# Expert weights for the block steps: float32 rows loaded and cast by the indirect loads, with no bfloat16 copy in memory

## The chip, the cores and the metric

One Trainium2 chip. The same program runs on 8 cores, each on one sequence of the batch. The time is the device time of the slowest core, in microseconds.

## What is computed

Each core has x of 2048 x 1024 (float32). The expert part works on the 2048 tokens with 8 experts, 2 for each token, and one shared expert.

```
def reference(x, w1, w2, v, w_router, wg, wu, wd, wg_s, wu_s, wd_s):
    x = x + layernorm(local_attention(layernorm(x)))   # 16 neighbours, tanh(proj+q) @ v scores
    x = x + layernorm(moe(layernorm(x)))
def moe(x):                                            # H = 1024, I = 1408, E = 8, K = 2
    cw = normalised top-2 of softmax(x @ w_router.T)
    g, u = x @ wg[e], x @ wu[e]
    y = sum over e of cw[e] * ((silu(g) * u) @ wd[e])
    return y + (silu(x @ wg_s) * (x @ wu_s)) @ wd_s
```

## The kernel before

Attention comes first, then the shared expert on all tokens while the router runs beside it, then 39 block steps of the routed experts, then the mix of the results and the last norm. A step takes 128 gathered tokens through one expert; even steps walk the blocks from the front and load into weight buffer 0, odd steps walk from the back and load into buffer 1, and a step's loads write only where the expert changes (the index is out of bounds otherwise). A set of weights is 128 rows of 33,792 elements in four pieces (gate and up in pieces 0 to 2, down in piece 3). The first set of each buffer and the shared set are cast straight from the float32 inputs into the buffers; the sets of the other loads are first cast in memory to bfloat16, mostly during attention, and the steps' indirect loads read those copies. All of these transfers are issued by GpSimd in one program order, and piece q for step s+2 is issued when step s has done with piece q.

Of the kernel before, what the change touches and what calls it, by code (L numbers as in the profile page):

```python
# [9 lines left out]
BF16 = mybir.dt.bfloat16  # L10
# [7 lines left out]
T, H, I, E = 2048, 1024, 1408, 8  # L18
# [8 lines left out]
PIECE = [8192, 8192, 6144, 11264]  # L27
# [3 lines left out]
NP = len(PIECE)  # L31
# [3 lines left out]

EORDER = [1, 6, 2, 5, 3, 4, 7, 0]
R_LAST, R_FIRST, R_SHARED = 6, 7, 8
NCAST = 6


K_LAST = 16


N0 = NSP * IC
# [31 lines left out]
    "v_var", "s_sqrt", "v_aff", "s_xn", "v_warm", "v_win", "s_q", "v_p",  # L76
    "t_win", "t_q", "t_p", "v_arg", "s_tanh", "t_sc", "v_scf", "t_sct", "v_sct",
    "v_nmx", "s_exp", "v_ub", "t_utr", "v_wtb", "t_band", "v_bev", "s_z", "v_x2", "st_x2",
    "cv_0", "cv_1", "cv_2", "cv_3", "cv_4", "cv_5_0", "cv_5_1", "cv_5_2", "cv_5_3", "cv_6",
    
    "ld_s0", "ld_s1", "ld_s2", "ld_s3", "ld_e0", "ld_e1", "ld_e2", "ld_e3",
    "v_var3", "s_sqrt3", "v_aff3", "s_xm", "t_xt", "v_xe", "t_lg", "v_lgm", "s_rexp", "v_oh",
    "t_rk", "v_pos", "st_xm0", "st_xm1", "st_xm2", "st_xm3", "st_xm4", "st_xm5", "v_tab", "v_xs0", "ld_iota", "v_ohc", "t_lst", "v_lst", "t_sel", "v_idx",
# [20 lines left out]
def build_program():  # L104
    nc = bass.Bass("TRN2", target_bir_lowering=False)
# [11 lines left out]
    d_id = nc.dram_tensor("ident", [128, 128], F32, kind="ExternalInput").ap()  # L117
    d_ones = nc.dram_tensor("ones", [128, 128], F32, kind="ExternalInput").ap()
    d_out = nc.dram_tensor("out", [T, H], F32, kind="ExternalOutput").ap()
    d_wb = [nc.dram_tensor(f"wb{q}", [(NCAST + 1) * 128, PIECE[q]], BF16, kind="Internal").ap()  # L120
            for q in range(NP)]
    d_x2 = nc.dram_tensor("x2_d", [T, H], F32, kind="Internal").ap()
    d_xm = nc.dram_tensor("xm_d", [T, H], BF16, kind="Internal").ap()
    d_ysh = nc.dram_tensor("ysh_d", [M0 * 128, H], F32, kind="Internal").ap()
# [2 lines left out]
    with ExitStack() as ctx:  # L127
        en = ctx.enter_context
        S = {n: en(nc.semaphore(n)) for n in SEMS}
# [116 lines left out]
        def buf_of(s):  # L246
            return s % 2 if s < NJ - 1 else 1
# [85 lines left out]
        def gpsimd_program(e):  # L333
            e.dma_start(out=idb[:], in_=d_id).then_inc(S["ld_const"], 16)
            e.dma_start(out=onesb[:], in_=d_ones).then_inc(S["ld_const"], 16)
            e.dma_start(out=trib[:], in_=d_tri).then_inc(S["ld_const"], 16)
            e.dma_start(out=vsp[:], in_=d_vsp.rearrange("(c p) j -> p c j", p=128)).then_inc(
                S["ld_const"], 16)
            e.dma_start(out=band[:], in_=d_band).then_inc(S["ld_const"], 16)
            e.dma_start(out=wrt[:], in_=d_wrt.rearrange("(c p) j -> p c j", p=128)).then_inc(  # L340
                S["ld_const"], 16)
            e.dma_start(out=w1s[:], in_=d_w1.rearrange("(c p) j -> p c j", p=128)).then_inc(
                S["ld_w"], 16)
            e.dma_start(out=w2s[:], in_=d_w2.rearrange("(c p) j -> p c j", p=128)).then_inc(
                S["ld_w"], 16)

            def cast(row, q):
                sem = f"cv_{row}" if row < NCAST - 1 else f"cv_{row}_{q}"
                rows = slice(row * 128, (row + 1) * 128)
                e.dma_start(out=d_wb[q][rows, :].rearrange("p (c j) -> (p c) j", j=1024),  # L350
                            in_=d_wp[q][rows, :].rearrange("p (c j) -> (p c) j", j=1024),
                            max_dma_last_dim=4096).then_inc(S[sem], 16)

            def cast_last(k):

                q, r0 = k // 4, R_LAST * 128 + k % 4 * 32
                e.dma_start(out=d_wb[q][r0:r0 + 32, :].rearrange("p (c j) -> (p c) j", j=1024),
                            in_=d_wp[q][r0:r0 + 32, :].rearrange("p (c j) -> (p c) j", j=1024),
                            max_dma_last_dim=4096).then_inc(S["cv_6"], 16)

            def cast_in(b, row, q, sem):

                e.dma_start(out=wbuf[b][:, PBASE[q]:PBASE[q] + PIECE[q]].rearrange(  # L363
                                "p (c j) -> p c j", j=1024),
                            in_=d_wp[q][row * 128:(row + 1) * 128, :].rearrange(
                                "p (c j) -> p c j", j=1024)).then_inc(S[sem], 16)

            for row in range(NCAST - 2):
                for q in range(NP):
                    cast(row, q)  # L370
            cast(NCAST - 2, 0)

            bc_xs, bc_eo = [e.to_reg(n - 1) for n in (T, NJ * 128)]
            bc_w = {n: e.to_reg(n * 128 - 1) for n in (2, 4, NCAST, NCAST + 1)}

            def gather(j):
                e.indirect_dma_start(
                    out=xs[j % 3][:], out_offset=None, in_=d_xm,
                    in_offset=bass.IndirectOffsetOnAxis(ap=idxx[:, block_of(j):block_of(j) + 1], axis=0),
                    bounds_check=bc_xs, oob_is_err=False).then_inc(S[f"ld_xs{j % 3}"], 16)  # L380

            def load(s, q):

                b, i = buf_of(s), s // 2
                n = 2 * i if i <= 3 else NCAST if i < K_LAST else NCAST + 1
                if q == 0 and s % 2 == 0 and i <= 3:
                    for row in range(n - 2, min(n, NCAST - 1)):
                        e.wait_ge(S[f"cv_{row}"], 16 * NP)  # L390
                if s in (6, 7):
                    e.wait_ge(S[f"cv_{NCAST - 1}_{q}"], 16)
                if s == 2 * K_LAST and q == 0:
                    e.wait_ge(S["cv_6"], 16 * 4 * NP)
                e.indirect_dma_start(  # L395
                    out=wbuf[b][:, PBASE[q]:PBASE[q] + PIECE[q]], out_offset=None,
                    in_=d_wb[q][0:n * 128, :],
                    in_offset=bass.IndirectOffsetOnAxis(
                        ap=idxw[:, block_of(s):block_of(s) + 1], axis=0),
                    bounds_check=bc_w[n], oob_is_err=False).then_inc(S[f"lw{q}_{b}"], 16)  # L400

            e.wait_ge(S["t_q"], NSP * HC)
            e.wait_ge(S["t_p"], NSP * HC)
            e.wait_ge(S["t_band"], 10)
            for q in (0, 2):
                cast_in(1, R_SHARED, q, f"ld_s{q}")
            for q in (1, 2, 3):
                cast(NCAST - 2, q)  # L410
            attention_over(e)
            e.wait_ge(S["s_z"], TT)
            for q in (1, 3):
                cast_in(1, R_SHARED, q, f"ld_s{q}")
            cast(NCAST - 1, 0)
            e.wait_ge(S["s_xm"], TT)
            e.wait_ge(S["st_x2"], 16 * TT)
            for q in range(NP):
                cast_in(0, R_FIRST, q, f"ld_e{q}")
            for q in range(1, NP):  # L420
                cast(NCAST - 1, q)
            e.wait_ge(S["t_u"], IC)
            e.wait_ge(S["t_lg"], 1)
            for i in range(3):
                r = e.memset(xs[i][:], 0.0)
            r.then_inc(S["v_xs0"], 1)
            e.wait_ge(S["v_idx"], 1)
            e.wait_ge(S["v_xs0"], 1)
            for i in range(XR):
                e.wait_ge(S[f"st_xm{i}"], 16 * xm_uses(i))  # L430
            for j in range(3):
                gather(j)

            for q in range(3):
                e.wait_ge(S["t_u"], N0 - IC + min(4 * q + 4, IC))
                cast_in(1, R_LAST, q, f"lw{q}_1")
            e.wait_ge(S["t_o"], 2 * M0)
            cast_in(1, R_LAST, 3, "lw3_1")
            e.wait_ge(S["v_tab"], 1)
            for s in range(NJ):  # L440
                nxt = next_of(s)
                if s + 3 < NJ:
                    e.wait_ge(S["t_xs"], s + 1)
                    gather(s + 3)
                if 8 <= s < 8 + 4 * NP:
                    cast_last(s - 8)
                for q in (0, 1, 3, 2):
                    if q == 3:
                        if s and next_of(s - 1) is not None:
                            e.wait_ge(S["t_o"], 2 * (M0 + s))  # L450
                            load(next_of(s - 1), 3)
                    elif nxt is not None:
                        e.wait_ge(S["t_u"], N0 + 3 * s + q + 1)
                        load(nxt, q)
            e.wait_ge(S["st_y0"], 16 * ((M1 + 1) // 2))
            e.wait_ge(S["st_y1"], 16 * (M1 // 2))
            for f in range(TT):
                if f >= 4:
                    e.wait_ge(S["v_ya"], f - 3)
                for k, buf in enumerate((eo1, eo2)):  # L460
                    e.indirect_dma_start(
                        out=buf[f % 4][:], out_offset=None, in_=d_eo,
                        in_offset=bass.IndirectOffsetOnAxis(
                            ap=sloti[k][:, f:f + 1], axis=0),
                        bounds_check=bc_eo, oob_is_err=False).then_inc(
                        S[f"ld_g{f % 4}"], 16)
# [1126 lines left out]
```

## Time and profile before

| | before |
|---|---|
| time, median of 3 (lowest to highest) | 1539.87 us (1537.39 to 1548.69) |
| profiled execution: its own time | 1549.99 us |
| profiled execution: span of the slowest core | 1548.5 us |
| spans of the 8 cores | 1506.0 to 1548.5 us |
| TensorE busy | 1185.7 us, 77% of the span |
| VectorE, ScalarE busy | 643.8 us, 519.7 us |
| GpSimd's DMA queue | 176.72 MB, 63.5% of 16 engines' span |

The profile is of the slowest core; the bytes of a DMA are those that it writes. A granted clock of 1.00 is full speed. The 40 slices of the page (38.7 us each), in tenths of busy time:

```profile
PE   0577888697643279889999999997999899998000
DVE  4148588687866252621112222221222122221688
ACT  1147978778843143111111112111111111111112
PEclk9799999898865689999999999998999999999555
DMA  9999999999999977996482473499369611956894
GB/s 248 138 106 108 111 111 104 138 108 143 125 151 145 176 128 160 165 151 96 96 187 64 150 280 88 107 308 245 81 112 307 231 47 55 343 195 249 296 324 161
```

Attention fills slices 1 to 12, the shared expert about 13 to 20, the steps 21 to 36, and the mix the rest.

### The profile page before, as it was taken

Reading aid. Unit: us, or ns where it says so; the run is one execution under the profiler, and the core shown is the slowest. Engines: PE = TensorE matmul, PEld = TensorE weight load, DVE = VectorE, ACT = ScalarE, POOL = GpSimd, SP = SyncE. Lnnn points to the kernel's source line nnn. Section 1 sums busy time; section 2 is a strip of 40 time slices with the busy share of each in tenths; the row PEclk is TensorE's granted clock in tenths of the full one; section 3 lists DMA queues with packets and bytes.
Section 4 is the critical chain, followed back from the end, with each engine's and each line's share of the span. In section 5 each row is a group of like instructions: output and inputs, shape, how many; then the busy total and the mean of one; then the engine's idle time right before and its main releaser. Section 6 shows DMA issues by size and latency. Waiting matters only on the chain.

```text
span 1548.5 us, 19049 instructions; the slowest of 8 cores (1506.0 to 1548.5 us)
## 1 busy us (share of the span) xinstructions
PE 1185.7 (77%) x6405; PEld 552.2 (36%) x6405; DVE 643.8 (42%) x1252; ACT 519.7 (34%) x568; POOL 263.0 (17%) x286
## 2 busy tenths in 40 slices
PE   0577888697643279889999999997999899998000
PEld 0232333232211134334445555553554455554000
DVE  4148588687866252621112222221222122221688
ACT  1147978778843143111111112111111111111112
POOL 3000000000000001000013333332333233320430
PEclk9799999898865689999999999998999999999555
DMA  9999999999999977996482473499369611956894
GB/s 248 138 106 108 111 111 104 138 108 143 125 151 145 176 128 160 165 151 96 96 187 64 150 280 88 107 308 245 81 112 307 231 47 55 343 195 249 296 324 161
DMA packets 87789, 253.13 MB, mean 163 GB/s; under 512 B 25103, under 2 KB 25487, under 8 KB 82576
## 3 DMA queue, kind: packets, MB, share of 16 engines
q0 software_dynamic: 65712, 176.72, 63.5%
q1 hardware_dynamic: 19680, 71.00, 12.8%
q10 hardware_dynamic: 2304, 4.20, 0.8%
q8 instruction: 55, 0.90, 0.2%
q14 instruction: 38, 0.31, 0.1%
HBM read 554.30 MB, written 110.36 MB: 429 GB/s over the span
## 4 chain that ended last, share of the span: by engine, by line
PE 60%; DVE 10%; DMA 9%; ACT 7%; issue 5%; DVEq 4%; another core or an unknown queue 3%; POOL 0%; ACTq 0%; POOLq 0%; SPq 0%
PE po L746 12%; PE pg L716 11%; PE pu L722 11%; DMA wbuf<-wb,idxw 5%; ACT arg L821 4%; PE pg L665 4%; PE psc L516 4%; PE po L684 4%; PE pu L672 4%; PE pq L489 3%; PE pq L500 2%; DMA wrtb<-wrt 2%; DVE arg L982 2%; DMA ysh_d<-yo 1%
## 5 line engine op out<-in xcount | busy, mean ns | idle before, releaser
L821 ACT ACTIVATE arg<-arg 128x2048 bf16<-128x2048 bf16 x128 | 237.5, 1900 | 46.1 <-DVE arg L982 45.9
L879 ACT ACTIVATE sg<-pg 128x512 bf16<-128x512 f32 x161 | 92.0, 572 | 432.6 <-PE pg L716 289.9
L395 POOL DMA_INDIRECT wbuf<-wb,idxw x148 | 146.9, 993 | 413.1 <-PE pu L722 225.0
L716 PE MATMUL pg<-wbuf,xT 128*128 128x512 bf16 (+1 forms) x936 | 206.1, 363 | 6.3 <-DMA wbuf<-wb,idxw 5.0
L746 PE MATMUL po<-wbuf,hT 128*128 128x512 bf16 x858 | 199.1, 389 | 14.9 <-DMA wbuf<-wb,idxw 14.9
L516 PE MATMUL psc<-arg,vspb 128*16 128x512 bf16 x512 | 147.5, 419 | 75.4 <-ACT arg L821 74.9
L722 PE MATMUL pu<-wbuf,xT 128*128 128x512 bf16 (+1 forms) x936 | 204.5, 361 | 0.0
L1398 DVE TENSOR_TENSOR hb<-sg,pu 128x512 bf16<-128x512 bf16 (+1 forms) x117 | 75.3, 643 | 295.6 <-PE pu L722 295.6
L982 DVE TENSOR_TENSOR arg<-pjw,qw 128x2048 bf16<-128x2048 bf16 x128 | 154.6, 1223 | 47.1 <-PE psc L516 43.6
L886 ACT ACTIVATE yo<-po 128x512 f32<-128x512 f32 x110 | 65.4, 597 | 300.5 <-PE po L746 227.8
L746 PEld LDWEIGHTS po<-wbuf,hT 128*128 128x128 bf16 x858 | 85.5, 100 | 122.5 <-issue 26.4
L722 PEld LDWEIGHTS pu<-wbuf,xT 128*128 128x128 bf16 x936 | 91.7, 98 | 94.0 <-issue 0.5
L1407 DVE COPY hT<-pth 128x512 bf16<-128x512 bf16 (+1 forms) x117 | 46.5, 398 | 183.3 <-PE pth L735 183.3
L665 PE MATMUL pg<-xmfm,wbuf 128*128 128x512 bf16 x352 | 88.0, 395 | 36.3 <-DMA wbuf<-wp 35.2
L716 PEld LDWEIGHTS pg<-wbuf,xT 128*128 128x128 bf16 x936 | 86.9, 98 | 78.4 <-issue 8.5
L363 POOL DMA_DIRECT2D wbuf<-wp x12 | 6.5, 546 | 542.1 <-PE pB L547 241.0
L516 PEld LDWEIGHTS psc<-arg,vspb 128*16 128x16 bf16 x512 | 39.7, 93 | 158.8 <-issue 130.0
L1398 DVE TENSOR_TENSOR hsh<-sg,pu 128x512 bf16<-128x512 bf16 x44 | 30.2, 687 | 143.6 <-PE pu L672 134.2
L672 PE MATMUL pu<-xmfm,wbuf 128*128 128x512 bf16 x352 | 85.0, 385 | 2.9 <-DVE hsh L1398 2.9
L684 PE MATMUL po<-wbuf,hsh 128*128 128x512 bf16 x352 | 80.2, 388 | 7.7 <-DVE hsh L1398 3.9
L489 PE MATMUL pq<-xnw,w1s 128*128 128x512 bf16 x256 | 67.3, 410 | 12.5 <-DMA w2s<-w 12.5
L665 PEld LDWEIGHTS pg<-xmfm,wbuf 128*128 128x128 bf16 x352 | 34.7, 100 | 78.6 <-issue 41.7
(186 smaller groups left out, 1052.5 us busy)
## 6 DMA issues: line engine op xcount, KB each, us to landing
wb<-wp POOLq DMA_DIRECT2D x12, 2048.0 KB, 169.4
eo_d<-yo SPq DMA_DIRECT2D x39, 512.0 KB, 2.9
wb<-wp POOLq DMA_DIRECT2D x6, 2816.0 KB, 186.2
wbuf<-wp POOLq DMA_DIRECT2D x6, 2048.0 KB, 23.8
wb<-wp POOLq DMA_DIRECT2D x6, 1536.0 KB, 158.6
wbuf<-wp POOLq DMA_DIRECT2D x3, 2816.0 KB, 56.8
x<-x SPq DMA_DIRECT2D x4, 2048.0 KB, 22.7
x_d<-x SPq DMA_DIRECT2D x16, 512.0 KB, 16.3
```

Source lines behind the costliest of these rows:

```text
L395: e.indirect_dma_start(out=wbuf[b][:, PBASE[q]:PBASE[q] + PIECE[q]], out_offset=None, in_=d_wb[q][0:n * 128, :], in_offset=bass.IndirectOf ...
L489: r = e.matmul(pq[0][:, 0:512], w1s[:, k * H + c * 128: k * H + (c + 1) * 128], xnw[:, k * XW: k * XW + 512], start=(k == 0), stop=(k == H ...
L516: r = e.matmul(psc[0:16, 0:512], vsp[:, c * 31 + 15 - k: c * 31 + 31 - k], arg[n % NARG][:, ci * 512:(ci + 1) * 512], start=(i == 0 and ci ...
L665: r = e.matmul(pg[n % 2][:, 0:512], wb[:, o:o + 128], xmfm[g][:, k * 512:(k + 1) * 512], start=(k == 0), stop=(k == HC - 1))
L672: r = e.matmul(pu[n % 2][:, 0:512], wb[:, o:o + 128], xmfm[g][:, k * 512:(k + 1) * 512], start=(k == 0), stop=(k == HC - 1))
L684: r = e.matmul(po[hh][:, 0:512], hsh[:, ic * 512 + j * 128: ic * 512 + (j + 1) * 128], wb[:, DBASE + ic * H + hh * 512: DBASE + ic * H + h ...
L716: r = e.matmul(pg[n % 2][:, 0:w], xT[j % 2][:, k * 128:(k + 1) * 128], wbuf[buf_of(j)][:, o:o + w], start=(k == 0), stop=(k == HC - 1))
L722: r = e.matmul(pu[n % 2][:, 0:w], xT[j % 2][:, k * 128:(k + 1) * 128], wbuf[buf_of(j)][:, o:o + w], start=(k == 0), stop=(k == HC - 1))
L746: r = e.matmul(po[hh][:, 0:512], hT[j % 2][:, ic * 128:(ic + 1) * 128], wbuf[buf_of(j)][:, o:o + 512], start=(ic == 0), stop=(ic == IC - 1))
L821: e.activation(arg[n % NARG][:], arg[n % NARG][:], AF.Tanh).then_inc(S["s_tanh"], 1)
L982: e.tensor_tensor(arg[n % NARG].rearrange("p (c t) -> p c t", t=512), pjw3[sp % 2][:, cs, 9 + k:521 + k], qw3[sp % 2][:, cs, :], op=A.add) ...
L1398: e.tensor_tensor(dst, sg[n % 2][:, 0:w], pu[n % 2][:, 0:w], op=A.mult).then_inc(S["v_h"], 1)
```

## The change

The bfloat16 copies in memory and all casts into them are gone, with their waits. The indirect loads of the steps take the float32 rows of the inputs as their source and cast on the way into the weight buffer. The rest stays.

```diff
@@ -35,10 +35,6 @@
 
 EORDER = [1, 6, 2, 5, 3, 4, 7, 0]
 R_LAST, R_FIRST, R_SHARED = 6, 7, 8
-NCAST = 6
-
-
-K_LAST = 16
 
 
 N0 = NSP * IC
@@ -76,8 +72,6 @@
     "v_var", "s_sqrt", "v_aff", "s_xn", "v_warm", "v_win", "s_q", "v_p",
     "t_win", "t_q", "t_p", "v_arg", "s_tanh", "t_sc", "v_scf", "t_sct", "v_sct",
     "v_nmx", "s_exp", "v_ub", "t_utr", "v_wtb", "t_band", "v_bev", "s_z", "v_x2", "st_x2",
-    "cv_0", "cv_1", "cv_2", "cv_3", "cv_4", "cv_5_0", "cv_5_1", "cv_5_2", "cv_5_3", "cv_6",
-    
     "ld_s0", "ld_s1", "ld_s2", "ld_s3", "ld_e0", "ld_e1", "ld_e2", "ld_e3",
     "v_var3", "s_sqrt3", "v_aff3", "s_xm", "t_xt", "v_xe", "t_lg", "v_lgm", "s_rexp", "v_oh",
     "t_rk", "v_pos", "st_xm0", "st_xm1", "st_xm2", "st_xm3", "st_xm4", "st_xm5", "v_tab", "v_xs0", "ld_iota", "v_ohc", "t_lst", "v_lst", "t_sel", "v_idx",
@@ -117,8 +111,6 @@
     d_id = nc.dram_tensor("ident", [128, 128], F32, kind="ExternalInput").ap()
     d_ones = nc.dram_tensor("ones", [128, 128], F32, kind="ExternalInput").ap()
     d_out = nc.dram_tensor("out", [T, H], F32, kind="ExternalOutput").ap()
-    d_wb = [nc.dram_tensor(f"wb{q}", [(NCAST + 1) * 128, PIECE[q]], BF16, kind="Internal").ap()
-            for q in range(NP)]
     d_x2 = nc.dram_tensor("x2_d", [T, H], F32, kind="Internal").ap()
     d_xm = nc.dram_tensor("xm_d", [T, H], BF16, kind="Internal").ap()
     d_ysh = nc.dram_tensor("ysh_d", [M0 * 128, H], F32, kind="Internal").ap()
@@ -344,20 +336,6 @@
             e.dma_start(out=w2s[:], in_=d_w2.rearrange("(c p) j -> p c j", p=128)).then_inc(
                 S["ld_w"], 16)
 
-            def cast(row, q):
-                sem = f"cv_{row}" if row < NCAST - 1 else f"cv_{row}_{q}"
-                rows = slice(row * 128, (row + 1) * 128)
-                e.dma_start(out=d_wb[q][rows, :].rearrange("p (c j) -> (p c) j", j=1024),
-                            in_=d_wp[q][rows, :].rearrange("p (c j) -> (p c) j", j=1024),
-                            max_dma_last_dim=4096).then_inc(S[sem], 16)
-
-            def cast_last(k):
-
-                q, r0 = k // 4, R_LAST * 128 + k % 4 * 32
-                e.dma_start(out=d_wb[q][r0:r0 + 32, :].rearrange("p (c j) -> (p c) j", j=1024),
-                            in_=d_wp[q][r0:r0 + 32, :].rearrange("p (c j) -> (p c) j", j=1024),
-                            max_dma_last_dim=4096).then_inc(S["cv_6"], 16)
-
             def cast_in(b, row, q, sem):
 
                 e.dma_start(out=wbuf[b][:, PBASE[q]:PBASE[q] + PIECE[q]].rearrange(
@@ -365,13 +343,8 @@
                             in_=d_wp[q][row * 128:(row + 1) * 128, :].rearrange(
                                 "p (c j) -> p c j", j=1024)).then_inc(S[sem], 16)
 
-            for row in range(NCAST - 2):
-                for q in range(NP):
-                    cast(row, q)
-            cast(NCAST - 2, 0)
-
             bc_xs, bc_eo = [e.to_reg(n - 1) for n in (T, NJ * 128)]
-            bc_w = {n: e.to_reg(n * 128 - 1) for n in (2, 4, NCAST, NCAST + 1)}
+            bc_w = e.to_reg(E * 128 - 1)
 
             def gather(j):
                 e.indirect_dma_start(
@@ -383,21 +356,13 @@
 
 
 
-                b, i = buf_of(s), s // 2
-                n = 2 * i if i <= 3 else NCAST if i < K_LAST else NCAST + 1
-                if q == 0 and s % 2 == 0 and i <= 3:
-                    for row in range(n - 2, min(n, NCAST - 1)):
-                        e.wait_ge(S[f"cv_{row}"], 16 * NP)
-                if s in (6, 7):
-                    e.wait_ge(S[f"cv_{NCAST - 1}_{q}"], 16)
-                if s == 2 * K_LAST and q == 0:
-                    e.wait_ge(S["cv_6"], 16 * 4 * NP)
+                b = buf_of(s)
                 e.indirect_dma_start(
                     out=wbuf[b][:, PBASE[q]:PBASE[q] + PIECE[q]], out_offset=None,
-                    in_=d_wb[q][0:n * 128, :],
+                    in_=d_wp[q][0:E * 128, :],
                     in_offset=bass.IndirectOffsetOnAxis(
                         ap=idxw[:, block_of(s):block_of(s) + 1], axis=0),
-                    bounds_check=bc_w[n], oob_is_err=False).then_inc(S[f"lw{q}_{b}"], 16)
+                    bounds_check=bc_w, oob_is_err=False).then_inc(S[f"lw{q}_{b}"], 16)
 
 
 
@@ -406,19 +371,14 @@
             e.wait_ge(S["t_band"], 10)
             for q in (0, 2):
                 cast_in(1, R_SHARED, q, f"ld_s{q}")
-            for q in (1, 2, 3):
-                cast(NCAST - 2, q)
             attention_over(e)
             e.wait_ge(S["s_z"], TT)
             for q in (1, 3):
                 cast_in(1, R_SHARED, q, f"ld_s{q}")
-            cast(NCAST - 1, 0)
             e.wait_ge(S["s_xm"], TT)
             e.wait_ge(S["st_x2"], 16 * TT)
             for q in range(NP):
                 cast_in(0, R_FIRST, q, f"ld_e{q}")
-            for q in range(1, NP):
-                cast(NCAST - 1, q)
             e.wait_ge(S["t_u"], IC)
             e.wait_ge(S["t_lg"], 1)
             for i in range(3):
@@ -442,8 +402,6 @@
                 if s + 3 < NJ:
                     e.wait_ge(S["t_xs"], s + 1)
                     gather(s + 3)
-                if 8 <= s < 8 + 4 * NP:
-                    cast_last(s - 8)
                 for q in (0, 1, 3, 2):
                     if q == 3:
                         if s and next_of(s - 1) is not None:
```

## Rows read from the trace of the kernel before

**Rows 1.** Waits of TensorE: line, releaser, us in total, times, longest.

```profile
PE pg L665 <- DMA wbuf<-wp: 35.2, 1, 35.2
PE po L746 <- DMA wbuf<-wb,idxw: 14.9, 4, 5.7
```

**Rows 2.** Chain of waits, two steps: start, length, what.

```profile
957.34 4.75 PE po L746 x22
...
972.65 4.75 PE po L746 x22
```

**Rows 3.** Windows: busy us (count) PE, PEld, DVE, ACT, POOL; clock, DMA share, GB/s.

```profile
200.00:300.00 100.00, 77.83 (x405) 29.73 (x402) 78.85 (x132) 78.30 (x59) 0.00 (x0) 0.94 0.99 121
...
505.00:515.00 10.00, 9.17 (x43) 3.97 (x41) 6.71 (x21) 5.09 (x7) 0.00 (x0) 1.00 1.05 193
...
1040.00:1075.00 35.00, 26.99 (x140) 12.84 (x138) 6.27 (x13) 4.57 (x8) 10.63 (x12) 0.90 0.99 287
...
1325.00:1340.00 15.00, 15.00 (x89) 7.73 (x88) 3.29 (x8) 2.88 (x5) 4.64 (x6) 1.00 1.01 371
```

## Prediction

> Two places are touched. At the hand-over from attention to the shared expert TensorE stands 35.2 us for a piece of the shared weights [rows 1], which lies in the queue behind the casts of whole weight sets. In the steps TensorE works through, 15.3 us a step [rows 2], and the sets come just in time: 14.9 us of waits at the down product [rows 1], and 27.0 us busy of 35.0 in one stretch [rows 3].
>
> Removed: seven casts of a set in memory. During attention they fill the DMA engines (0.99 busy, 121 GB/s written [rows 3]), but ScalarE and VectorE bound that stage, so only the end of it gains: the 35.2 us, and some 5 us for the clock and for lighter traffic beside the first loads. That is 40 us saved.
>
> Added: each set that a step loads is 17.3 MB read in place of 8.65. Bfloat16 loads ran at up to 371 GB/s at full DMA share; the memory casts at 121 GB/s written and 242 read, 363 together; so I take 365 GB/s for the bytes on the larger side. A set then takes 47 us where it took 24. A buffer is free for about three steps less its own products, 49 us, so a lone set just fits. But both buffers change expert near each other in three stretches: 95 us for two sets and 13 us for stores and gathers beside them, against 49 + 15 = 64 us of work at hand. That leaves 44 us of stall a pair, where 8 us stood before [rows 3]: 36 more, three times, 108 us. Sum: 1540 - 40 + 108 = 1608 us.
>
> The strongest way to the other side: if on the slowest core the two buffers' changes lie further apart, each set hides within its 49 us, hardly a stall is left, and the saving stands with today's waits gone: about 1505 us.
>
> I predict 1606 us, 1545 to 1680. Faster by over 1%: 0.17, within 1%: 0.13, slower by over 1%: 0.70.

## The result and the profile after

| | before | after |
|---|---|---|
| time, median (lowest to highest) | 1544.28 us (1537.39 to 1559.2, 4 runs) | 1639.57 us (1637.52 to 1645.33, 4 runs) |
| ratio, 95% interval | | 1.0636 (1.057 to 1.0701) |
| span of the profiled run's slowest core | 1548.5 us (core 3) | 1643.8 us (core 4) |
| spans of the 8 cores | 1506.0 to 1548.5 us | 1537.9 to 1643.8 us |
| GpSimd's DMA queue, written | 176.72 MB | 116.16 MB |

The change made the kernel 6.4% slower, some 95 us. An execution in which the clock of one die was lowered is left out, here and below. The page of after: slices of 41.1 us, in tenths, and the queue of GpSimd (packets, MB, share of 16 engines).

```profile
PE   0677797886539989998999898379965999468100
PEclk9799999899768999999999999689977999879555
DMA  9400001012419591057249429961699118976884
GB/s 247 69 1 1 1 1 51 1 52 38 103 44 189 132 176 65 31 105 157 71 147 179 109 67 191 171 131 50 134 184 203 52 40 177 184 147 204 294 315 171
...
q0 software_dynamic: 35504, 116.16, 37.8%
```

Two things are to be seen. During attention (slices 3 to 11) the DMA row is nearly empty where it stood at 9, and PE has nearly the same digits: the casts had cost that stage little. And among the steps there are three holes in PE, each under a DMA row of 9 (the last runs into a 7), with the clock down in the same slices. The queue wrote 60.56 MB less: seven bfloat16 copies of a set, 8.65 MB each.

Waits of TensorE on core 4 of after (line, releaser: us, times, longest), which answer to [rows 1]; po is the down product, pg the gate product:

```profile
PE po L704 <- DMA wbuf<-wp,idxw: 68.5, 8, 12.6
PE pg L674 <- DMA wbuf<-wp,idxw: 57.6, 9, 11.9
```

The wait at the shared expert, 35.2 us on core 3 and 18.2 on core 4 before, is gone. In its place stand 126.1 us of waits for the steps' loads, where core 4 had 16.5 and core 3 19.9.

Three stretches of windows, core 4, before and then after: until the steps, the steps, the mix (columns: busy us of PE, PEld, DVE, ACT and POOL with counts, then clock, DMA share, GB/s written).

```profile
793.00:1418.00 625.00, 602.97 (x3463) 308.89 (x3461) 139.82 (x272) 112.32 (x195) 193.48 (x201) 0.99 0.58 182
0.00:793.00 793.00, 580.81 (x2943) 242.83 (x2944) 414.31 (x834) 385.14 (x347) 37.02 (x55) 0.89 0.92 138
1418.00:1532.00 114.00, 0.00 (x0) 0.00 (x0) 89.75 (x146) 22.20 (x26) 33.22 (x32) 0.50 0.77 263
```

```profile
765.00:1525.00 760.00, 632.09 (x3463) 315.58 (x3463) 140.27 (x273) 111.72 (x194) 183.28 (x185) 0.91 0.64 137
0.00:765.00 765.00, 579.18 (x2942) 242.44 (x2942) 413.64 (x834) 385.30 (x347) 18.16 (x30) 0.90 0.34 75
1525.00:1643.00 118.00, 0.25 (x2) 0.00 (x0) 89.78 (x146) 22.80 (x27) 34.40 (x32) 0.52 0.73 259
```

So core 4 gains 28 us up to the steps (37 on core 3: they begin at 764.8 instead of 801.9), loses 135 us in the steps, and 4 us behind them. Of the 135, TensorE idles 106 us more, and the same 3463 matmuls take 29 us longer at a mean clock of 0.91 instead of 0.99.

The stretches of two sets together, core 4, before and then after; they answer to the pair in [rows 3]:

```profile
1000.00:1070.00 70.00, 61.32 (x332) 30.22 (x331) 13.88 (x27) 10.32 (x18) 22.33 (x24) 0.95 1.00 306
1145.00:1200.00 55.00, 51.34 (x303) 26.47 (x302) 11.70 (x24) 9.83 (x17) 16.88 (x18) 1.00 1.01 354
1300.00:1350.00 50.00, 50.00 (x287) 25.55 (x286) 11.54 (x22) 9.39 (x17) 15.91 (x16) 1.00 1.00 387
```

```profile
990.00:1095.00 105.00, 62.90 (x313) 29.61 (x312) 13.35 (x26) 9.83 (x17) 18.90 (x19) 0.80 0.99 178
1185.00:1270.00 85.00, 54.00 (x276) 25.62 (x273) 11.49 (x22) 9.24 (x16) 15.91 (x16) 0.82 1.01 197
1375.00:1475.00 100.00, 65.13 (x312) 30.23 (x311) 13.22 (x26) 9.83 (x17) 15.91 (x16) 0.83 0.96 182
880.00:925.00 45.00, 33.52 (x177) 16.17 (x175) 7.21 (x14) 5.76 (x10) 9.95 (x10) 0.89 0.86 167
1295.00:1345.00 50.00, 50.00 (x301) 26.30 (x299) 12.64 (x25) 9.69 (x17) 16.06 (x17) 1.00 0.17 54
```

At a full DMA share the core writes 178 to 197 GB/s instead of 306 to 387: about half the written bytes per microsecond, as each comes from twice as many read. TensorE idles 42.1, 31.0 and 34.9 us in the three long stretches, where it idled 8.7, 3.7 and 0 us before. Slices of 10 us show the engines full for some 110, 100 and 100 us in them. The fourth row is a lone set, and it too costs 11.5 us. The last row is a stretch in which all loads are skipped; its DMA share is 0.17.

### The profile page after: what moved, and what is told of

It reads as the page before. It is cut to its first block, busy times and chain, and to the rows that moved or that the text cites. A ratio compares the mean times of both kernels' runs of the same rounds, so it can differ in the third digit from the quotient of the medians.

```text
span 1643.8 us, 18992 instructions; the slowest of 8 cores (1537.9 to 1643.8 us)
## 1 busy us (share of the span) xinstructions
PE 1211.5 (74%) x6405; PEld 558.0 (34%) x6405; DVE 643.7 (39%) x1252; ACT 519.8 (32%) x568; POOL 235.8 (14%) x246
## 3 DMA queue, kind: packets, MB, share of 16 engines
q0 software_dynamic: 35504, 116.16, 37.8%
HBM read 753.26 MB, written 49.81 MB: 489 GB/s over the span
## 4 chain that ended last, share of the span: by engine, by line
PE 55%; DMA 14%; DVE 10%; ACT 6%; issue 6%; another core or an unknown queue 4%; DVEq 4%; ACTq 0%; POOL 0%; POOLq 0%; SPq 0%
DMA wbuf<-wp,idxw 11%; PE po L704 10%; PE pg L674 10%; PE pu L680 9%; PE po L642 4%; PE psc L474 4%; PE pg L623 4%; ACT arg L779 4%; PE pu L630 3%; PE pq L447 3%; PE pq L458 2%; DMA wrtb<-wrt 2%; DVE arg L940 2%; PE pB L505 1%
## 5 line engine op out<-in xcount | busy, mean ns | idle before, releaser
L704 PE MATMUL po<-wbuf,hT 128*128 128x512 bf16 x858 | 209.0, 403 | 68.5 <-DMA wbuf<-wp,idxw 68.5
L674 PE MATMUL pg<-wbuf,xT 128*128 128x512 bf16 (+1 forms) x936 | 214.4, 374 | 58.9 <-DMA wbuf<-wp,idxw 57.6
L779 ACT ACTIVATE arg<-arg 128x2048 bf16<-128x2048 bf16 x128 | 237.5, 1900 | 45.8 <-DVE arg L940 45.5
L360 POOL DMA_INDIRECT wbuf<-wp,idxw x148 | 146.8, 992 | 550.8 <-PE pu L680 314.7
L680 PE MATMUL pu<-wbuf,xT 128*128 128x512 bf16 (+1 forms) x936 | 209.4, 368 | 0.0
L458 PE MATMUL pq<-xnw,w2s 128*128 128x512 bf16 x256 | 61.8, 385 | 0.0
```

The lines of the kernel that those rows point to most:

```text
L360: e.indirect_dma_start(out=wbuf[b][:, PBASE[q]:PBASE[q] + PIECE[q]], out_offset=None, in_=d_wp[q][0:E * 128, :], in_offset=bass.IndirectOf ...
L674: r = e.matmul(pg[n % 2][:, 0:w], xT[j % 2][:, k * 128:(k + 1) * 128], wbuf[buf_of(j)][:, o:o + w], start=(k == 0), stop=(k == HC - 1))
L680: r = e.matmul(pu[n % 2][:, 0:w], xT[j % 2][:, k * 128:(k + 1) * 128], wbuf[buf_of(j)][:, o:o + w], start=(k == 0), stop=(k == HC - 1))
L704: r = e.matmul(po[hh][:, 0:512], hT[j % 2][:, ic * 128:(ic + 1) * 128], wbuf[buf_of(j)][:, o:o + 512], start=(ic == 0), stop=(ic == IC - 1))
L779: e.activation(arg[n % NARG][:], arg[n % NARG][:], AF.Tanh).then_inc(S["s_tanh"], 1)
```

## The experiments

The kernel before was less steady beside these kernels: on the chip of experiments 1 to 4 it took 1528.8 us once and 1551.8 to 1566.5 us in four more executions, and 1575.3 us in its only one on the chip of experiments 5 and 6. So I lean on the waits of single cores and on the kernels' times against each other more than on a ratio. Experiments 4, 5 and 6 were executed once each.

**1. The new loads alone.** All casts stay, nobody reads what they write; only the loads change.

```diff
+                b = buf_of(s)
...
-                    in_=d_wb[q][0:n * 128, :],
+                    in_=d_wp[q][0:E * 128, :],
```

> The changed loads alone: the steps' indirect loads read the float32 rows and cast, and all seven casts of a set into memory are still issued where they were, though nobody reads them. My account: the casts cost only the wait at the shared expert (15.7 to 35.2 us on the cores of the kernel before) and a little beside the steps, so the saving of some 35 us is not had and the stalls of the steps stand: 1670 to 1685 us against 1640 for the whole change. Rival: the casts' removal brought more than that, and the loads cost more than 130 us: over 1700 us.

Measured: 1724.5 us (1705.4 to 1725.9). Waits on core 3, its slowest:

```profile
PE pg L708 <- DMA wbuf<-wp,idxw: 81.9, 13, 16.9
PE po L738 <- DMA wbuf<-wp,idxw: 68.8, 8, 11.6
...
PE pg L657 <- DMA wbuf<-wp: 39.6, 1, 39.6
```

The rival has it. (The waits at the shared expert before went from 6.6 us, on core 5, to 35.2.) The wait at the shared expert is back (39.6 us), but the waits in the steps are also larger than in the whole change, 150.7 us against 119.2 on the same core, and core 3 needs 793 us for the steps, from 815.5 to 1608, against 760 on the slowest core of the change. The casts still issued during the steps share full DMA engines with the wide loads; that this is where the extra 32 us of waits come from was not separated further. So the casts' removal is worth some 40 us beside narrow loads (next run) and about 85 us beside wide ones: on core 3 the steps begin 51 us earlier, at 764.8 us, and take 33 us less. The wide loads by themselves cost some 180 us against the 1544 us of the kernel before in the first series, not 130.

**2. The removal alone.** As after, but the loads copy bfloat16 rows.

```diff
+    d_wh = [nc.dram_tensor(f"wh{q}", [E * 128, PIECE[q]], BF16, kind="ExternalInput").ap()
+            for q in range(NP)]
...
-                    in_=d_wp[q][0:E * 128, :],
+                    in_=d_wh[q],
```

> The removal alone: no cast in memory, and the steps' loads copy bfloat16 rows from an input that holds the upper halves of the float32 words, laid out before the launch (the output differs by that truncation). My account: 35 to 40 us less than before at the shared expert, and the stalls of the loads (20 us on the profiled core) smaller, as nothing shares the DMA engines: 1485 to 1505 us. Rival: the casts in memory never cost the path anything that is not lost again later: 1530 to 1545 us.

Measured: 1500.6 us (1499.6 to 1502.8). Core 1, the slowest, and then the pairs of core 4:

```profile
PE po L706 <- DMA wbuf<-wh,idxw: 11.2, 1, 11.2
```

```profile
960.00:1010.00 50.00, 49.74 (x292) 26.05 (x296) 11.50 (x23) 9.83 (x17) 15.18 (x16) 1.00 1.01 372
1100.00:1140.00 40.00, 39.79 (x237) 21.09 (x240) 10.12 (x20) 7.45 (x13) 13.73 (x14) 1.00 1.01 408
1250.00:1300.00 50.00, 49.74 (x286) 25.68 (x290) 10.86 (x22) 9.24 (x16) 15.85 (x16) 1.00 0.97 390
```

As my account said: two narrow sets together keep the DMA engines full for only about 50 us, and TensorE never lacks a weight in them. The saving of the removal is real. Its size is less sure: about 40 us against the 1540 us of the first series, but 28 us against the quickest execution of the kernel before on this chip and 51 to 66 against the four others. The change loses it and 100 more to the loads.

**3. The cast without the bytes.** As experiment 2, with the same rows read as another two-byte type.

```diff
-                    in_=d_wh[q],
+                    in_=d_wh[q].bitcast(F16),
```

> As the run with the bfloat16 source, but the same rows are read as float16 and cast to bfloat16 on the way (other values, same bytes read and written, as many elements cast as in the change). Theory, the bytes on the larger side set the time of a set: it runs like that kernel, within 10 us (about 1495 us), at 300 GB/s or more written at full DMA share. Rival, the cast in the DMA engines sets the pace, whatever the bytes: a set takes as long as in the change, some 190 GB/s written, and the kernel takes about 1640 us.

Measured: 1502.0 us (1499.9 to 1503.5). The same windows of core 4:

```profile
960.00:1010.00 50.00, 49.74 (x291) 25.96 (x295) 11.07 (x22) 9.80 (x17) 15.28 (x16) 1.00 1.02 358
1100.00:1140.00 40.00, 39.79 (x237) 21.07 (x240) 10.12 (x20) 7.45 (x13) 13.33 (x14) 1.00 1.03 408
1250.00:1300.00 50.00, 49.74 (x283) 25.54 (x287) 11.29 (x22) 9.24 (x16) 15.87 (x16) 1.00 0.98 387
```

Row for row nearly the rates of experiment 2, with every element cast: the cast has no price here, the read bytes have.

**4 and 5. The loads of one buffer alone.** The loads of the other buffer are bounded to index 0.

```diff
-            bc_w = e.to_reg(E * 128 - 1)
+            bc_w = [e.to_reg(E * 128 - 1), e.to_reg(0)]      # experiment 5: the two swapped
...
-                    bounds_check=bc_w, oob_is_err=False).then_inc(S[f"lw{q}_{b}"], 16)
+                    bounds_check=bc_w[b], oob_is_err=False).then_inc(S[f"lw{q}_{b}"], 16)
```

> The change, but the loads of the odd steps into buffer 1 are bounded to index 0, so that next to nothing of them is moved (those steps compute with stale weights); the loads of buffer 0 stand. Theory of the prediction, stalls come from the two buffers' sets falling together: lone sets of about 50 us hide within their steps, TensorE's waits for the steps' loads fall from 126 us on the profiled core to under 25, and the time is 1500 to 1520 us. Rival, each float32 set is too slow by itself: about half of the stalls stay, 1560 to 1580 us.

> The counterpart of the run with buffer 0's loads alone: now the loads of the even steps are bounded to index 0 (those steps compute with stale weights), and buffer 1's stand. Theory, most of the stall comes from two sets at once: lone sets of buffer 1 leave waits of 10 to 35 us on each core, so that both lone figures together stay clearly under the 45 to 126 us of the whole change; 1510 to 1530 us. Rival, the loads of buffer 1 are the slow ones by themselves: waits of some 50 to 90 us on cores 3, 4 and 6, 1570 to 1600 us.

Measured: buffer 0 alone 1524.2 us, buffer 1 alone 1535.5 us. Core 4's waits, first with buffer 0's loads (four sets on this core, from the bytes of its queue), then with buffer 1's (three sets):

```profile
PE po L704 <- DMA wbuf<-wp,idxw: 24.5, 5, 8.4
PE pg L674 <- DMA wbuf<-wp,idxw: 8.3, 3, 3.9
```

```profile
PE po L704 <- DMA wbuf<-wp,idxw: 8.2, 4, 4.8
```

32.8 and 8.2 us, 41 together, where both at once make 126.1. On core 3 it is 18.0 and 29.0 against 119.2, on core 6 5.5 and 36.6 against 105.3. So on the three cores that ended last, 60 to 67% of the wait for these loads exists only when both buffers load. That does not hold on every core: core 5 has 25.2 and 37.8 against 78.7, and core 2 has 26.8 and 28.4 against 45.5.

Some 3 to 5 us of each of these sums is a wait at the last step, which the cores without any set have in experiment 6 too.

Leaving out one buffer also takes traffic off the memory for every core. In the first of the two runs the first two lone sets of core 4 got nothing from that. The second of them kept the DMA engines full from about 997 to 1053 us:

```profile
1020.00:1030.00 10.00, 6.10 (x23) 2.43 (x23) 0.96 (x2) 0.60 (x1) 2.53 (x3) 0.83 1.01 197
1040.00:1050.00 10.00, 7.02 (x34) 3.10 (x33) 2.35 (x5) 1.19 (x2) 3.96 (x4) 1.00 0.97 208
1050.00:1060.00 10.00, 6.42 (x21) 2.62 (x23) 0.00 (x0) 0.60 (x1) 0.00 (x0) 0.66 0.36 102
```

It cost some 10.5 us of TensorE in these slices, where the pairs cost 31 to 42. The 32.8 us left are over the 25 that I expected, and 1524.2 us over my 1520: a lone float32 set is not wholly hidden. The next two sets of the run went at up to 256 GB/s and cost only 2 to 3 us each. In the second run all three sets were near 220 GB/s, so part of its small figure is the rate; its 1535.5 us is over my 1530, and its waits of 8.2 us on core 4 to 37.8 on core 5 go beyond my 10 to 35 at both ends.

**6. Half of the cores.** On cores 1, 3, 5 and 7 all of the steps' loads are skipped.

```diff
+                e.tensor_scalar(b, b, cst[:, C_OFF:C_OFF + 1], None, op0=A.add)
+                e.drain()
                 e.scalar_tensor_tensor(idxw[:], ij, 128.0, b, op0=A.mult, op1=A.add)
...
+        in_maps[b]["cst"][:, C_OFF] = BIG if b % 2 else 0.0
```

> The change, but on cores 1, 3, 5 and 7 a constant puts every index of the steps' weight loads out of bounds, so only cores 0, 2, 4 and 6 move sets in the steps (the others compute with stale weights). Theory, a set's 47 us is what one core's own DMA engines need for 17.3 MB read: on the four loading cores TensorE's waits for these loads stay near those of the change (99, 46, 126 and 105 us on cores 0, 2, 4 and 6), and the time is 1630 to 1645 us. Rival, the eight cores share memory bandwidth and that sets the rate: the waits on those four cores fall by half or more, the rate at full DMA share rises clearly above 190 GB/s written, and the time is under 1580 us.

Measured: 1584.7 us. Core 4, waits, the three stretches of pairs and two slices of 10 us:

```profile
PE po L704 <- DMA wbuf<-wp,idxw: 42.9, 8, 7.9
PE pg L674 <- DMA wbuf<-wp,idxw: 35.2, 8, 7.5
```

```profile
975.00:1050.00 75.00, 53.37 (x267) 25.39 (x270) 11.48 (x22) 8.63 (x15) 15.86 (x16) 0.86 1.00 227
1155.00:1215.00 60.00, 40.93 (x190) 18.71 (x191) 8.55 (x17) 6.35 (x11) 11.89 (x12) 0.83 1.02 232
1340.00:1405.00 65.00, 38.15 (x178) 17.39 (x178) 7.83 (x15) 5.76 (x10) 7.92 (x8) 0.82 1.01 185
...
1330.00:1340.00 10.00, 9.95 (x63) 5.39 (x62) 2.91 (x6) 2.26 (x4) 3.97 (x4) 1.00 1.10 257
1340.00:1350.00 10.00, 8.70 (x57) 4.70 (x54) 2.60 (x5) 1.69 (x3) 2.75 (x3) 1.00 1.01 161
```

Between the two theories. The waits on cores 0, 2, 4 and 6 are 68.0, 6.5, 78.1 and 76.5 us against 99.0, 45.5, 126.1 and 105.3, and the rate at full share in the first two pairs is 227 and 232 GB/s written instead of 178 and 197. The third pair has 185 GB/s only. There the rate falls from 257 to 161 GB/s between two slices, and in the second of them cores 1 and 5, until then without loads, are at a full DMA share with their last work, 296 and 302 GB/s written after 74 and 95. So a part of the cost of a set hangs on what the other cores move; that they meet in the memory is likely, but not shown apart. With half of the cores quiet for most of the steps core 4 still waits 78 us. Its steps take 760 us in the change, 710 here, and the steps of the cores without loads 606: of 154 us that the loads cost core 4 in the change, some 50 hang on the loads of the other four cores. The two kernels ran on different occasions, and this one once.

## Why the forecast of a slowdown held, and where its size was short

**The main cause.** The kernel is 6.4% slower because each set of expert weights that the steps load is now 17.3 MB read instead of 8.65, and the two weight buffers change expert close together. A pair of sets then fills the DMA engines for 100 to 110 us where narrow ones need 50 to 70, and TensorE runs out of weights: 126.1 us of waits on the slowest core against 16.5 on the same core before. With bfloat16 rows as the source, and all casts gone as in the change, the kernel took 1500.6 us against 1639.6: the wide loads cost 139 us, more than the some 40 that the casts' removal brings.

**The saving ahead of the steps** was forecast as 40 us: the wait for the shared expert's weights, held up behind the casts, plus 5. On core 3, the slowest before, it held: the wait of 35.2 us is gone and the steps begin 37 us earlier. On core 4, which ended last after the change, the wait had been 18.2 us, and the gain is 28 us, 12 less than forecast. With the casts gone and bfloat16 rows loaded, the kernel took 1500.6 us, against 1540 in the first series and 1528.8 in the quickest execution on the same chip. It was right, too, that emptying the DMA engines during attention frees next to nothing there: the shared expert begins at 497.5 us instead of 500.7 on core 4, at 497.1 instead of 497.6 on core 3.

**The time of a set** was forecast as 47 us, from 365 GB/s on the larger side. It held for the pairs: at full share core 4 wrote 178, 197 and 182 GB/s, other traffic included, so at most twice that was read, and a pair took 100 to 110 us where 108 were forecast. The argument behind it was loose, as it set the sum of read and written bytes, for the casts in memory, beside the bytes of one side alone, for the loads. What the runs show is firmer: a cast of the same number of elements from a two-byte source went at 358 to 408 GB/s, as fast as a plain copy, so the bytes read set the time and the cast does not.

**What that rate hangs on** was left open. With the loads of every second core skipped, core 4 wrote 227 and 232 GB/s in its first two pairs and the kernel took 1584.7 us. In the third pair, when the skipping cores had come to the full DMA share of their last work, core 4 was back at 185. The Trainium skill says, in "HBM Reference", section Specifications (TRN2), that the two cores of a domain share the memory's bandwidth, about 358 GB/s each when both stream and about 425 for one alone. This case agrees in kind: the rate written rose by about a quarter while the odd cores were quiet. An estimate from the page's two figures is a fifth. Which cores form a pair no run here shows.

**The stalls of the pairs** were forecast as 44 us for each of three, against work for 64 us at hand. The three stretches show 42.1, 31.0 and 34.9 us of idle TensorE, so the mechanism was right and the size a little too large: the growth over the kernel before is 96 us for the three, not 108. Loading buffer 0 alone left 32.8 us of waits on core 4, and buffer 1 alone 8.2, against 126.1 for both: the coincidence makes most of the stall there, and 60% of it on cores 3 and 6. On cores 2 and 5, which did not end last, it makes little or none.

**The step that failed: "a lone set just fits"**, a set of 47 us in the 49 us that its buffer is free. It does not, quite. The one lone change of core 4 cost 11.5 us of idle TensorE, and with buffer 0's loads alone 32.8 us of waits were left, some 28 of them at its four sets. I had counted 13 us for stores and gathers beside a pair, and none beside a lone set: this one took 62 us from its first issue at 857.1 us to the landing of its last piece at 919.1, with the engines full nearly throughout. The wait is longest at the down product. Its piece may be loaded only after the down product before it in that buffer, behind other pieces in the full engines. On core 4 it was issued at 880.8 us and landed 38.3 us later, and TensorE stood at it from 911.2:

```profile
880.82 38.26 DMA wbuf<-wp,idxw
```

No run loaded that piece otherwise, so how much of the cost is its order stays open. The rate counts as well: the later two lone sets with buffer 0 alone, at up to 256 GB/s written, cost 2 to 3 us each.

**The term that was left out: the clock.** The sum took a stall as the idle time alone. But the granted clock fell with each one: it was 0.80 to 0.83 on average over the pair stretches and 1.00 between them, and the same 3463 matmuls of the steps took 632.1 us instead of 603.0. These 29 us are nearly the whole of the 33 between the forecast 1606 us and the measured 1639.6. The other terms were off too, and it is in part luck that they nearly cancel. The idle time grew by 106 us against 108 forecast, with 12 less from the pairs and 11.5 from the lone set. Core 4 saved 12 us less ahead of the steps and took 4 more behind them, but came from 1532 us and not from the 1540 of the sum. (The sum itself gave 1608 us.)

**The strongest way to the other side** was that changes of expert lie further apart on the slowest core. Two of the eight cores did end about where they were: core 2 waited 45.5 us and ended at 1537.9, 4 us later than before, and core 7 waited 55.1 us and ended at 1547.6, 16 later. On core 2 the waits with one buffer at a time, 26.8 and 28.4 us, add up to no less than those with both, as they should where changes lie apart; on core 7, 6.1 and 8.4 us do not. And both cores began the steps 51 us earlier than before, so a larger saving helped them as much. The time is that of the slowest core in any case, and cores 3, 4 and 6 had pairs.

**Not foreseen: the two halves of the change are not a plain sum.** With the new loads and the casts kept, the kernel took 1724.5 us. Removing the casts is worth some 40 us beside narrow loads and about 85 beside wide ones. On the slowest core of that run 33 us of the 85 lie in the steps, where the last casts share the DMA engines with the wide loads, and 51 ahead of them, where the loads do not differ. That the sharing makes the 33 us was not shown apart, and 51 against 37 is a difference between executions that has no cause on record.

## What to carry to other kernels

A copy in a narrower type, made while the DMA engines have nothing better to do, is not waste: it halves what must be read later, when the reads are on the path. Before taking it out, find the burst in which several loads fall together, divide its read bytes by the rate at full DMA share, and set that against the work at hand for just that stretch; averages over the stage (the DMA share was 0.58 in the steps) say nothing of it. Then add to each stall what TensorE loses on its clock, here 29 us for 106 us of idle time.

## What the runs showed of the hardware

- A cast on the way by an indirect load, between types of two bytes, cost next to nothing: 358, 408 and 387 GB/s written with float16 to bfloat16, 372, 408 and 390 without a cast, in the same stretches; 1502.0 us against 1500.6.
- Indirect loads whose indices are out of bounds take no DMA time that shows, although the page counts them as reads. It tells 753.26 MB read after the change and 433.18 with bfloat16 rows as the source: the difference is 8.65 MB for each of 37 sets, though a core moves only seven. And it tells the same 753.26 MB when one buffer's loads are left out. Where all weight loads are skipped, the DMA share is 0.17 and 54 GB/s are written by the rest. On cores that skip all their sets the queue's written bytes fall to 55.62 MB, while GpSimd still spends about 0.99 us on each of the 148 issues.
- The rate of one core's loads hangs on what the other cores move: 178 and 197 GB/s written in two pairs of core 4 became 227 and 232 when the loads of the odd cores were taken away, and it fell from 257 to 161 from one slice of 10 us to the next, the one in which cores 1 and 5 came to a full DMA share.
